# Two graph-attention layers: mask and gathered score of a chunk joined by VectorE and transposed once, in place of two matmuls into one sum

### Which function is being tuned?

```python
e = (Wh @ a1)[:, None] + (Wh @ a2)[None, :]
e = leaky_relu(e, 0.2)
scores = where(adj > 0, e, -9e15)
attention = softmax(scores, axis=1)      # 8192 x 8192, very sparse adj (int32)
h_prime = attention @ Wh                 # then elu (layer 0) or relu (layer 1), and the residual
```

### What does the change do?

VectorE computes `mask * MASKED + score` for a chunk in one operation, reading the gathered score column broadcast over the free dimension, into one of two new fp32 buffers. TensorE transposes that into the same place in PSUM. The wait for the gathered rows moves from TensorE to VectorE. The order of the steps has one place more (`JOIN`), so that all stages behind it come one step later; the masks of the first layer are made in `others`, behind the join, instead of in `ahead`. In the second layer the stages behind the join come one half step later.

```diff
+JOINED = 2
-MASK, SCORE, TOP, ATTEND = 3, 4, 5, 6
-RECIPROCALS, SUMS, RESIDUAL, VARIANCE, ROOTS, TABLE, DOTS, STORE = 7, 8, 10, 11, 13, 15, 16, 20
+MASK, JOIN, SCORE, TOP, ATTEND = 3, 4, 5, 6, 7
+RECIPROCALS, SUMS, RESIDUAL, VARIANCE, ROOTS, TABLE, DOTS, STORE = 8, 9, 11, 12, 14, 16, 17, 21
 def turn_halves():
-        at = max(at + 1, 2 * last + 10)
+        at = max(at + 1, 2 * last + 11)
-        masked_identity = sb("masked_identity", [P, P], BF16)
+        joined = [sb(f"joined{k}", [P, SEG * P]) for k in range(JOINED)]
 # ScalarE, step2
-                scored, turned, spread = Part.at(h - 8), turned_at(h - 1), Part.at(h - 4)
+                scored, turned, spread = Part.at(h - 9), turned_at(h - 1), Part.at(h - 5)
 # VectorE
             def make_mask(L, t, k):
-                    dve.wait_ge(L.s2_spread, g + 1 - MASKS)
+                    dve.wait_ge(L.joined, g + 1 - MASKS)
+            def join(L, t, k):
+                c0, n = t.segments[k]
+                g = t.segment + k
+                if L.n:
+                    s = Part(g)
+                    dve.wait_ge(L.rows_in[s.slot], (s.slot_chunks + s.chunks) * 16)
+                elif k == 0:
+                    dve.wait_ge(L.rows_in[t.slot], (t.slot_chunks + t.chunks) * 16)
+                dve.wait_ge(L.masked, g + 1)
+                if g >= JOINED:
+                    dve.wait_ge(L.s2_spread, g + 1 - JOINED)
+                for c in range(n):
+                    at = slice(c * P, (c + 1) * P)
+                    last = V.scalar_tensor_tensor(
+                        out=joined[g % JOINED][:, at], in0=masks[g % MASKS][:, at], scalar=MASKED,
+                        in1=chunk_rows(L, t, c0 + c)[:, D:D + 1].to_broadcast((P, P)), op0=ALU.mult, op1=ALU.add)
+                last.then_inc(L.joined, 1)
             def score(L, t):
                 for k in range(len(t.segments)):
+                    if k >= 2:
+                        join(L, t, k)
+                        yield
                     score_part(L, t, k)
 # ahead(n), and others(n) behind copy_turned for n <= HEAD
-                    if w.back(MASK):
-                        for k in range(len(w.back(MASK).segments)):
-                            make_mask(L, w.back(MASK), k)
 # others(n), ahead of the reciprocals
+                    if w.back(JOIN):
+                        for k in range(len(w.back(JOIN).segments))[:2]:
+                            join(L, w.back(JOIN), k)
+                            yield
+                    if w.back(MASK):
+                        for k in range(len(w.back(MASK).segments)):
+                            make_mask(L, w.back(MASK), k)
+                            yield
 # VectorE, step2
-                sloped, summed, copied, cur = Part.at(h - 6), turned_at(h - 3), turned_at(h - 4), Part.at(h)
+                sloped, summed, copied, cur, here = Part.at(h - 7), turned_at(h - 3), turned_at(h - 4), Part.at(h), Part.at(h - 2)
                 if cur:
                     make_mask(L, cur.tile, cur.k)
+                if here:
+                    join(L, here.tile, here.k)
 # TensorE
             def spread_s2(L, t, k):
-                if L.n:
-                    s = Part(g)
-                    pe.wait_ge(L.rows_in[s.slot], (s.slot_chunks + s.chunks) * 16)
-                elif k == 0:
-                    pe.wait_ge(L.rows_in[t.slot], (t.slot_chunks + t.chunks) * 16)
-                pe.wait_ge(L.masked, g + 1)
+                pe.wait_ge(L.joined, g + 1)
                 for c in range(n):
-                    out = s2_buffer(L, g)[:, c * P:(c + 1) * P]
-                    T.matmul(out, chunk_rows(L, t, c0 + c)[:, D:D + 1].to_broadcast((P, P)), identity[:, :],
-                             start=True, stop=False)
-                    last = T.matmul(out, masks[g % MASKS][:, c * P:(c + 1) * P], masked_identity[:, :],
-                                    start=False, stop=True)
+                    at = slice(c * P, (c + 1) * P)
+                    last = T.transpose(s2_buffer(L, g)[:, at], joined[g % JOINED][:, at], identity[:, :])
 # TensorE, step2
-                scored, copied, cur = turned_at(h), turned_at(h - 2), Part.at(h - 2)
+                scored, copied, cur = turned_at(h), turned_at(h - 2), Part.at(h - 3)
```

More of the change, by code:

```diff
@@ L399, in __init__ @@
                 self.rows_in = [s(f"rows_in{r}") for r in range(ROWS)]
-                self.masked, self.s2_spread, self.sloped = s("masks_made"), s("s2_spread"), s("slopes_made")
+                self.masked, self.joined = s("masks_made"), s("scores_joined")
+                self.s2_spread, self.sloped = s("s2_spread"), s("slopes_made")
                 self.scored, self.topped, self.shifted, self.probs = (
@@ L424, in gat_kernel @@
         room_runs = len(list(itertools.groupby(chunks for p in range(NT) for _, chunks in units_of(p))))
-        dve_consts = 4 + room_runs + 1 + BITS + 1
+        dve_consts = 4 + room_runs + 1 + BITS
         block = ctx.enter_context(nc.Block())
@@ L963, in make_consts @@
                                           None, ALU.mult))
-                c.inc(V.tensor_scalar(masked_identity[:, :], identity[:, :], MASKED, None, ALU.mult))
                 c.wait()
@@ L1297, in others @@
                         yield
[L1298 to L1301, removed]
                     if w.back(ATTEND):
```

### What did one profiled run look like?

How to read it: one execution, slowest core, us unless ns; L and a number is a source line. 1 busy time by engine, 2 the same in 40 slices (tenths; PEclk the granted TensorE clock), 3 DMA queues, 4 the chain that set the end, 5 groups by cost and what they waited for, 6 DMA issues and landing times.

```text
span 1234.5 us, 20885 instructions
## 1 busy us (share of the span) xinstructions
PE 716.6 (58%) x6221; PEld 478.2 (39%) x6221; DVE 653.4 (53%) x3962; ACT 699.0 (57%) x931; POOL 450.6 (36%) x608
## 2 busy tenths in 40 slices
PE   0756177878777777777766777766311001009886
PEld 0444145654443344333333434334211001009875
DVE  7762054455666666666666566567600000016998
ACT  4552056458888888898888888854100000007765
POOL 0032642023324242424342433336577777710000
PEclk9865578788889987898999898875555555559999
DMA  9599276589999999999999999920122111100000
GB/s 353 229 194 320 30 246 255 196 297 375 371 393 420 420 412 398 408 418 420 419 419 407 398 400 412 394 89 18 25 27 27 26 27 27 26 10 6 19 23 24
DMA packets 51125, 289.54 MB, mean 235 GB/s; under 512 B 27232, under 2 KB 29152, under 8 KB 34496
## 3 DMA queue, kind: packets, MB, share of 16 engines
q1 hardware_dynamic: 32096, 274.89, 55.2%
q0 software_dynamic: 10688, 11.14, 5.9%
q10 hardware_dynamic: 8224, 2.13, 2.3%
HBM read 281.76 MB, written 6.36 MB: 233 GB/s over the span
## 4 chain that ended last, share of the span: by engine, by line
PE 20%; DVE 18%; issue 16%; another core or an unknown queue 11%; DMA 7%; ACT 3%; POOL 1%; DVEq 1%; ACTq 0%; POOLq 0%
PE packed L1584 11%; DMA adj<-in_adj 7%; PE sum_ps L1653 2%; DVE found L1024 2%; PE starts_ps L1608 2%; PE s_ps L1628 2%; PE edges_ps L1608 1%; ACT signs L791 1%; ACT scores L803 1%; DVE probsT L1180 1%; DVE ranked L1063 1%; DVE place L1120 1%; DVE lower L1047 1%; DVE scores L1149 1%
## 5 line engine op out<-in xcount | busy, mean ns | idle before, releaser
L791 ACT ACTIVATE signs<-adj,minus_half 128x4096 bf16<-128x4096 int32 x128 | 473.7, 3701 | 94.9 <-issue 50.3
L1584 PE MATMUL packed<-signs,weights 128*128 128x512 bf16 x1024 | 298.3, 445 | 17.1 <-ACT signs L791 15.3
L628 POOL DMA_INDIRECT rows<-table,index_all x167 | 160.9, 964 | 125.7 <-issue 47.8
L638 POOL DMA_INDIRECT adj<-table,index_all x167 | 157.8, 945 | 60.2 <-issue 60.2
L1584 PEld LDWEIGHTS packed<-signs,weights 128*128 128x128 bf16 x1024 | 108.7, 111 | 160.3 <-issue 71.5
L670 POOL TENSOR_SCALAR pair_b<-pair_b 128x128 f32<-128x128 f32 x32 | 17.3, 542 | 322.5 <-ACT pair_b L832 322.4
L1024 DVE MAX8 found<-packed 128x8 f32<-128x256 f32 (+1 forms) x136 | 49.6, 408 | 142.8 <-PE packed L1584 139.8
L815 ACT ACTIVATE agg<-s_ps,s_slope 128x256 f32<-128x256 f32 (+3 forms) x72 | 36.1, 502 | 150.1 <-issue 93.5
L1653 PE MATMUL sum_ps<-rows,probsT 128*128 128x64 f32 x334 | 62.9, 331 | 81.6 <-DVE probsT L1180 81.1
L1653 PEld LDWEIGHTS sum_ps<-rows,probsT 128*128 128x128 f32 x334 | 53.8, 235 | 114.9 <-DVE probsT L1180 113.9
L1628 PE MATMUL s_ps<-identity,adj 128*128 128x128 f32 x226 | 51.9, 343 | 69.5 <-issue 50.0
(11 more groups left out here) (181 smaller groups left out, 1449.1 us busy)
## 6 DMA issues: line engine op xcount, KB each, us to landing
adj<-in_adj SPq DMA_DIRECT2D x128, 2048.0 KB
rows<-table,index_all POOLq DMA_INDIRECT x167
adj<-table,index_all POOLq DMA_INDIRECT x167
table<-table SPq DMA_DIRECT2D x32, 65.0 KB
out<-x_all SPq DMA_DIRECT2D x16, 128.0 KB
table<-table ACTq DMA_DIRECT2D x1, 1820.0 KB, 48.2
x_all<-in_x SPq DMA_DIRECT2D x1, 1792.0 KB, 7.9
table<-table ACTq DMA_DIRECT2D x1, 260.0 KB, 4.9
```

Of the source, the lines that this page charges most:

```text
L628: G.indirect_dma_start(chunk_rows(L, cur, c), None, table_d[L.n], bass.IndirectOffsetOnAxis(ap=col(index_all, cur.chunk + c), axis=0)).the ...
L638: G.indirect_dma_start(chunk_rows(L, s.tile, c), None, table_d[L.n], bass.IndirectOffsetOnAxis(ap=col(index_all, s.tile.chunk + c), axis=0 ...
L791: A.activation(signs[h][:, :], adj[cur.par][:, h * HALF:(h + 1) * HALF], ACT.Sign, bias=minus_half[:, :], accum_out=col(degree_all, 2 * cu ...
L1584: last = T.matmul(packed[cur.par][:, :], weights[:, bit * P:(bit + 1) * P], signs[h][:, b * WORDS:(b + 1) * WORDS], start=False, stop=(bit ...
```

### What were the times without the change?

| | |
|---|---|
| median of 3 runs | 1234.32 us (1230.32 to 1235.71) |
| the profiled execution's own time | 1236.28 us |
| its span | 1234.5 us |
| mean granted TensorE clock | 0.775 |
| busy TensorE / VectorE / ScalarE / GpSimd | 716.6 / 653.4 / 699.0 / 450.6 us |
| read from memory | 281.76 MB |

### Did it help?

The kernel now needs 1.9% more time.

The kernel takes 1260.28 us (median of 10 runs, 1255.99 to 1266.99) against 1235.74 us for the kernel before in its 10 runs: a ratio of 1.0188, 95% interval 1.0154 to 1.0223. (The ratios in this document are the recorded estimates with their intervals. They are not the quotients of the medians beside them, here 1.0199, and differ from those by up to 0.3%.) The profiled execution took 1264.88 us with a span of 1263.1 us, 28.6 us longer than the span before; about 4 us of that belong to this one execution, not to the change. The mean granted clock of TensorE went from 0.775 to 0.706.

A forecast was written before the change was run, and what follows sets the result against it. The prediction took DMA queues to bound 250 to 800 us, gathers 900 to 1150 us, and VectorE to decide the last stage. It summed 1234 + 20 (last stage) + 3 (wide tiles) + 3 (later order) = 1260 us, range 1246 to 1280.

The forecast's parts named there:

- VectorE's added operations lengthen the last stage by 0.8 us per pair of tiles: Last stage, 1140 to 1220 us: VectorE is nearly full, so four joins add 0.8 us per two tiles, 25 times, 20 us.
- The wide tiles (up to 20 chunks) ahead of that stage: Wide head tiles just before the last stage: bound by TensorE, which is relieved there; about 3 us more net.
- A lower clock of TensorE as a risk: TensorE, less busy, might be granted a lower clock; then the upper part of the range, up to 1280 us, holds.
- Half a microsecond more on VectorE per tile should vanish, and so should TensorE's relief: Loop, 250 to 800 us: DMA queues bound it, so VectorE's addition and TensorE's relief per 10.4 us tile change nothing.
- The order, one step later, costs 3 us: End of the first layer and second layer: everything behind the join comes one step later, another 3 us.
- The way to the other side: Loop, 250 to 800 us: TensorE-VectorE turns hold it; 0.7 us less per tile gives 39 us back, 1221 us; faster: chance 0.05.
- as forecast, nothing changed there: Second layer, 900 to 1150 us: the gathers pace the kernel, so the change adds or saves nothing.

### Why was the prediction right in its time, and in which steps it missed?

The change took two matmuls per chunk of 128 edges off TensorE, put one transpose in their place, and gave VectorE one more operation. The forecast was 1260 us (1246 to 1280), slower, and 1260.28 us was measured against 1235.74 us for the kernel before, a ratio of 1.0188 (1.0154 to 1.0223). The main cause was the one forecast: in the last stage of the second layer VectorE had no room, and the added operations made 18.3 of the 28.6 us by which the profiled execution was longer. But the loop that reads the adjacency matrix was forecast to lose nothing and lost 14.5 us in the same traces. That the sum met the total is luck, as shown at the end of this section.

**VectorE's added operations lengthen the last stage by 0.8 us per pair of tiles: right.** The step was that VectorE is busy 19.2 of every 20 us there, and that a 128x128 operation between neighbours costs 0.20 to 0.21 us, not the 0.27 to 0.29 us of its own record. Measured: 4.13 us per pair in place of 3.33 us, and with every join of these tiles done twice 4.93 us. The full step came 23 times and not 25, thus 18.3 us in place of 20. 0.80 us for each set of four joins, twice over, is VectorE's own time. The Trainium skill, "VectorE: DVE Perf Modes", section "The TRN2 errata — SBUF-src ops pay a fixed extra latency per instruction", gives VectorE 58 cycles plus the elements at 0.96 GHz where source and target lie in SBUF. An estimate from that page is (58 + 128) / 0.96 = 194 ns; the 0.20 us from start to start in this trace agree with it, the record's own 0.287 us does not.

**The wide tiles (up to 20 chunks) ahead of that stage: wrong in sign.** The forecast added 3 us there; the second layer came 5.7 us sooner to its fifth pair, so that it lost 12.6 us in the profiled executions and not 23. That TensorE weighs there is shown: with every transpose done three times the same stretch took 270.5 us in place of 260.9 us (266.6 us before). How the 5.7 us come about in detail was not tested. With the change in the second layer alone the kernel was 1.0141 (1.009 to 1.0193) times the kernel before.

**A lower clock of TensorE as a risk: right that it comes, wrong about where it costs.** In the last stage the granted clock was 0.50 in place of 1.00, 1.2 in place of 2.4 GHz, with 79 matmuls per 20 us in place of 144. With the transposes done three times the clock was 1.00 again and a pair still took 4.13 us: there VectorE sets the end, and a slow TensorE hides behind it.

**"Half a microsecond more on VectorE per tile should vanish, and so should TensorE's relief" in the loop that reads the adjacency matrix: the step that failed.** A DMA share of 1.01 was read as a loop with room on every engine. The loop went from 10.61 to 10.89 us per tile, 14.5 us over 51.5 tiles in the profiled executions. With the change in the first layer alone it took 10.80 us, and the kernel 1.0083 (1.0055 to 1.0111) times the time before; with the change in the second layer alone, which leaves this loop as it was, it took 10.69 us. The size of the loss lies anywhere from 6 to 14.5 us by these four traces. By the times of whole runs, the first layer's change (1.0083) stands about 8 us above its later order alone (1.0015, 0.9998 to 1.0032), and these intervals do not overlap. TensorE's relief did not vanish, it turned round: with less to do it was granted a clock of 0.81 to 0.84 in place of 0.86 to 0.90, and the packing matmuls, which the change does not touch, went from 437 to 458 ns on average: the median stayed at 379 ns, but 32% of them took over 450 ns in place of 24%. Sixteen of them per tile are 16 x 21 ns = 0.34 us, about the size of the loss. The sign conversions before waited 16.4 us for transfers between 300 and 800 us, and in the full change not at all. That margin goes with the later order by itself: with that order, the old matmuls and no join, they did not wait either, while the packing matmul took 437 ns and the tile 10.69 us. With three transposes in place of one for the two-chunk tiles of the first layer, thus more work on TensorE and the same on VectorE, the clock was 0.91 to 0.96, the packing matmul 418 ns and the tile 10.69 us, about 10 us less over the loop. The waits for transfers were back, at 22.8 us. So with the later order in place the loop takes 10.69 us at a packing matmul of 418 or 437 ns, and 10.80 to 10.89 us at 456 to 458 ns, and the join costs nothing there that shows at the higher clock. The Trainium skill, "TensorE: Matmul & The Clock Gate", section "What's actually happening", says that the default state is throttled and that activity releases the throttle; this loop agrees, with 0.81 to 0.84 at one transpose per chunk and 0.91 to 0.96 at three. The time of that run, 1.0142 (1.0073 to 1.021) against 1.0188 (1.0154 to 1.0223) for the full change, points the same way, but the intervals overlap, so the whole-kernel gain is not settled, and the stage times are one profiled execution each.

**The order, one step later, costs 3 us: near.** With the order alone, old matmuls and no join, the kernel was 1.0015 (0.9998 to 1.0032) times the time before, about 2 us that cannot be told from nothing. The drain of the first layer grew by 7.4 us, and the 13th tile was reached 5.8 us sooner; why the head tiles gain was not tested. The net is small, but it is the sum of two larger parts that the forecast did not have.

**The way to the other side,** in which less work per tile on TensorE gives back 39 us in the loop, did not come: the loop got longer, since less work went with a lower clock, and more work on TensorE at an unchanged join made it shorter again. Its price was also too high. The forecast took 0.7 us of relief per tile, though its own durations for two chunks (0.44 and 0.22 us, less 0.2 us) add up to 0.92 us, and neither is what the traces show from start to start at a clock of 1.00: 0.66 us for the old matmuls of two chunks, and 0.69 us for six transposes, thus 0.23 us for two, a relief of 0.43 us. At the clock of 0.50 that the change brought in the last stage the two transposes take 0.46 us, so that 0.20 us are left of it.

So the sum of 20 + 3 + 3 us met the total by luck, because the misses cancelled: in the profiled executions the second layer lost 12.6 us and not 23, the loop lost 14.5 us and not 0, and the head and the drain made 1.4 us together.

### What carries over to other kernels?

Before moving work from TensorE to another engine, look at its granted clock in each stage: here the matmuls that stayed on the path got slower when the others went. A DMA share of 1.0 does not say that the engines have room. Look at how long they wait for transfers: here 16.4 us in 500 us, and a later order alone took that away. In a stage where one engine is busy 19 of 20 us, price an added operation from start to start between neighbours, times its count; the record's own length says too much. Check a total that comes out right stage by stage, at marks that both traces have, since two misses can cancel.

### What did the runs show of the hardware that was not expected?

- More work made a stage faster: two extra transposes per chunk on TensorE took the loop from 10.89 us per tile (10.80 us in a second trace with the same loop) to 10.69 us, and the granted clock from 0.81 to 0.84 up to 0.91 to 0.96.
- In the last stage TensorE did 79 matmuls in 20 us at a clock of 0.50 and was busy 16.5 us; before, it did 144 at 1.00 and was busy 16.5 us. The busy share alone cannot tell the two apart.
- The stretch from the first gather of the second layer to the end of the long waits behind the gathers is as long in both traces, 233.8 us (as forecast, nothing changed there), 876.0 to 1109.8 us and 892.0 to 1125.8 us, though the last gather was issued 24 to 26 us before that end. What holds the engines in those last 24 us is put down to an unknown queue by the trace, and was not tried.
